# A new order for all engines, weighed values kept in the key tile, and eps added on VectorE

## The chip, the cores and the metric

The kernel runs on one Trainium2 chip, on all 8 cores. Each core takes one element of the batch of 8 and computes everything for it; the cores exchange nothing. The metric is the device time in microseconds of the slowest core. Three runs of the kernel before gave 191.51, 191.55 and 190.95 us: median 191.51.

## The reference

Two perceiver-like layers run one after the other on `x` (512 tokens of 256 features per core), with `ctx` (64 context rows of 256). The code cut to what is computed:

```python
# layer 0: cross attention and feed-forward, without layer norm
q, k, v = x @ Wq + bq, ctx @ Wk + bk, ctx @ Wv + bv        # 16 heads of 16
x = x + softmax(q k^T / 4) v @ Wo + bo
x = x + gelu(x @ W1 + b1) @ W2 + b2                        # 256 -> 1024 -> 256
# layer 1: causal self attention with rotary positions, on ln1(x)
h = ln1(x); q, k = rope(h @ sa_wq + b), rope(h @ sa_wk + b)
x = x + softmax(causal(q k^T / 4)) (h @ sa_wv + b) @ sa_wo + b
# "layer 2": cross attention with rotary positions, then feed-forward
h = ln2(x); q, k = rope(h @ ca_wq + b), rope(ctx @ ca_wk + b)
x = x + softmax(q k^T / 4) (ctx @ ca_wv + b) @ ca_wo + b
x = x + gelu(ln3(x) @ fc1_w + b) @ fc2_w + b
```

`ln` is (x - mean) / sqrt(var + 1e-5) * g + b. The kernel calls these three attentions layers 0, 1 and 2; layers 0 and 2 have a feed-forward.

## The kernel before

The 512 tokens are worked on as two halves (h = 0 and 1) of 256 tokens, and each half as two tiles of 128. A half goes through its own sequence of steps; half 1 of layer 1 also needs the keys and values of half 0, because the attention is causal. Nothing else joins the halves, so one half's matmuls can run while the other waits.

Matmuls that need accuracy are made of three products of float32r parts: every operand is split into a high part (a copy by ScalarE) and a low part (a subtraction by VectorE or POOL): weights in the step `wsplit`, turned activations in `turn`, the hidden layer in `hid`, and queries and keys in `hi` and `lo`. So each product of a tile by a 256 x 256 weight is six matmuls of 256 columns.

The steps of one attention half, in their order, are: layer norm (`stats`, `aggr`, `var`, `rstd`, `center`, `norm`; layers 1 and 2), `turn x` (transposes), `heads` (projections), `sine`, `rope`, `ropeadd`, `hi`, `lo`, `qflip` and `kflip` (transposes into the stacks of queries and keys), `peak` or `cpeak` (scores for the row maxima, VectorE reduces them), `shift` and `maxrow` (the maxima turned into a row and written into the query stack by a DMA of the SP queue), `score`, `dscore` or `cscore` (scores again, exponentials on ScalarE), `weigh` or `cweigh` (values weighed, on TensorE), a copy by ScalarE into the tile `out_t`, `tokens` and `scale` (back to token rows, divided by the sums), `turn a`, `rows` (output projection, added to the residual stream). A feed-forward half is `turn f`, eight `up` steps, eight `hid` steps and eight `down` steps of six matmuls each, and `out`.

`out_t` exists once. In layer 1 the step `weighed` (L1409) fills it group by group, and in the layers 0 and 2 `cweigh` (L1401); it is free again when the `tokens` steps have read it. The tile `key_split` holds the split keys until `kflip` (or `cflip` for the context's keys) has read them, and exists once too.

The order on each engine is not written out. `Plan.lay_down` lists the steps with what each needs and which buffers it holds. `Plan.order_steps` then plays the kernel through in time with a price for each step and engine (`KINDS`, `OTHERS`, `PE_TIME`, `CONST_TIME`), and each time an engine is free it takes the startable step with the highest priority: the longest way still to go, plus `FAVOUR` for half 0, plus `LEAN` for the kind and place, plus `NUDGE` for the single step. The result is a fixed program for each engine, which runs in that order on the chip with waits on semaphores; an engine whose next instruction waits does nothing else. The tables `LEAN` and `NUDGE` are numbers found by a search. `MOVED` names the steps whose engine is not the usual one (a split or a sum on the other one of VectorE and POOL, the second gelu of an `up` step on ScalarE in place of a copy by VectorE). `FILL` names steps ahead of which TensorE multiplies the identity with itself so many times (each is two matmul instructions in the profile); the result is not used. `LOADS` is the order of the loads on the SP queue; weights go through four `stage` buffers of 256 KB each, and a load waits there until its buffer's last split is done.

`var` adds eps on POOL (L1739), `rstd` takes the power -0.5 on POOL (L1744), and `norm` on VectorE (L1526) waits for it. The rotation of layer 2's context keys is `csine` on POOL (L1690, it needs the loads ctx_cos and ctx_sin), then `crope` (L1465) and `cadd` (L1469) on VectorE.

Of the kernel before, what the change touches and what calls it, by code (L numbers as in the profile page):

```python
# [81 lines left out]
    ("wload", "wq0", 0), ("const", "few_rows"), ("const", "ident"), ("wload", "x0", 0), ("const", "ctx"),  # L82
    ("wload", "w10", 2), ("const", "ck0"), ("wload", "x1", 0), ("const", "rope_sin"), ("wload", "w10", 3),
    ("wload", "wo1", 0), ("const", "ctx_rows1"), ("wload", "w20", 1), ("const", "ck1"), ("fetch", 0),
    ("const", "ctx_cos"), ("wload", "wk1", 0), ("wload", "w20", 3), ("fetch", 1), ("wload", "wo0", 0),
    ("wload", "w20", 0), ("const", "cv0"), ("wload", "w10", 1), ("const", "cv1"), ("wload", "w10", 0),
    ("wload", "wq1", 0), ("wload", "wv1", 0), ("wload", "co1", 0), ("const", "ctx_sin"), ("const", "rope_cos"),
    ("wload", "w20", 2), ("const", "cols"), ("const", "norm2"), ("const", "behind"), ("const", "norm1"),
    ("wload", "w11", 2), ("wload", "w21", 1), ("const", "rows_late"), ("wload", "w21", 0), ("wload", "w11", 0),
    ("wload", "w21", 2), ("wload", "w11", 3), ("wload", "w11", 1), ("const", "norm3"), ("wload", "w21", 3),  # L90
    ("wload", "cq1", 0),
# [1816 lines left out]
```

## Time and profile before

| | before |
|---|---|
| median of 3 runs | 191.51 us |
| the profiled execution, its own time | 191.73 us |
| its span, first to last instruction, slowest core | 190.1 us |
| spans of the 8 cores | 187.2 to 190.1 us |
| TensorE busy | 179.7 us (95%), 1560 matmuls |
| VectorE busy | 138.0 us (73%) |
| ScalarE busy | 116.6 us (61%) |
| POOL busy | 74.8 us (39%) |
| bytes moved by the loads' queue | 11.51 MB |

The profile page is of the slowest core. PE is TensorE's matmul pipe and PEld its weight loads, DVE is VectorE, ACT is ScalarE, SP issues all DMAs. Matmuls overlap in the pipe, so the durations of neighbours add up to more than the time that passes. Helper lines cover many steps: L1038 is every matmul that isn't a transpose, so such rows are told apart by their tiles. The front (to about 37 us) loads the weights and runs layer 0's attention, 37 to 70 is mostly layer 0's feed-forward, 70 to 131 layer 1, 131 to 161 layer 2's attention and from 161 on its feed-forward.

### The profile page before, as it was taken

The numbers are of one execution on the slowest core, as the hardware profiler recorded it, in microseconds if no ns is written. First come the engines' busy times: TensorE is split into PE (matmuls) and PEld (weight loads), VectorE is DVE, ScalarE is ACT, GpSimd is POOL, SyncE is SP. The second block draws the span as 40 slices with busy tenths as digits, with TensorE's granted clock in tenths as the row PEclk, the third lists the DMA queues.
The fourth block names the chain that finished last, engine by engine and source line by source line (L and its number), as shares of the span: only waits on it lengthen the run. The fifth ranks groups of instructions, "written<-read, shape, count | busy, mean of one in ns | idle before, by whom it ended". The sixth has DMA issues, their size and how long they took to land.

```text
span 190.1 us, 4185 instructions; the slowest of 8 cores (187.2 to 190.1 us)
## 1 busy us (share of the span) xinstructions
PE 179.7 (95%) x1560; PEld 156.1 (82%) x1560; DVE 138.0 (73%) x385; ACT 116.6 (61%) x248; POOL 74.8 (39%) x96
## 2 busy tenths in 40 slices
PE   7999998799999999998899999998999999999992
PEld 5889966499999998997777777776987886999992
DVE  5378965597178898999999997715998776586221
ACT  4379458784735459867987569794517548625440
POOL 5329740133873102497177312638613002321340
PEclk9999999999999999999999999999999999999999
DMA  5997593884000010402020000000000000000101
GB/s 118 253 281 183 177 211 113 184 221 186 0 0 3 0 55 0 114 3 103 15 76 33 5 2 3 4 0 3 0 0 7 0 3 3 2 0 3 55 0 55
DMA packets 7501, 11.77 MB, mean 62 GB/s; under 512 B 1493, under 2 KB 2874, under 8 KB 7482
## 3 DMA queue, kind: packets, MB, share of 16 engines
q1 hardware_dynamic: 7482, 11.51, 22.3%
q8 instruction: 12, 0.20, 0.4%
q14 instruction: 7, 0.06, 0.1%
HBM read 10.89 MB, written 0.52 MB: 60 GB/s over the span
## 4 chain that ended last, share of the span: by engine, by line
PE 60%; DMA 13%; DVE 11%; issue 5%; ACT 4%; POOL 4%; SPq 1%; POOLq 0%; DVEq 0%
PE bank L1038 52%; DMA stage<-in_wq 4%; DVE bank L1638 4%; DMA stage<-in_w 3%; PE bank L1171 3%; DMA stage<-in_wo 3%; DMA ctx_sin<-in_ctx_sin 2%; PE bank L1129 2%; DVE neg_max L1630 2%; POOL wo_lo L1733 1%; ACT kstack L1380 1%; PE bank L1212 1%; DMA qstack<-max_row 1%; DVE neg_max L1638 1%; PE bank L1274 1%
## 5 line engine op out<-in xcount | busy, mean ns | idle before, releaser
L1393 ACT ACTIVATE probs<-bank 128x512 f32<-128x512 f32 x56 | 29.2, 604 | 7.6 <-PE bank L1038 7.4
L1638 DVE CUSTOM_DVE_ANT_0 bank<-bank,behind 128x256 f32<-128x256 f32 (+3 forms) x64 | 29.1, 521 | 0.0
L1417 ACT ACTIVATE gelu<-bank,cols 128x256 f32<-128x256 f32 x32 | 15.1, 477 | 22.2 <-PE bank L1038 22.1
L1817 POOL TENSOR_SCALAR_AFFINE_SELECT probs<-probs 128x256 f32<-128x256 f32 (+1 forms) x24 | 11.9, 504 | 23.0 <-ACT probs L1393 22.6
L1810 POOL TENSOR_TENSOR hid_lo<-gelu,hid_hi 128x256 fp32r<-128x256 f32 x13 | 9.8, 752 | 24.8 <-DVE hid_hi L1666 13.1
L1038 PE MATMUL bank<-turned_hi,up_w_hi 128*128 128x256 f32 x64 | 18.5, 289 | 0.2 <-DVE turned_lo L1532 0.2
L1038 PE MATMUL bank<-down_w_hi,hid_hi 128*128 128x256 f32 x64 | 18.2, 285 | 0.0
L1038 PE MATMUL bank<-turned_hi,up_w_lo 128*128 128x256 f32 x64 | 18.1, 283 | 0.0
L1038 PE MATMUL bank<-turned_lo,up_w_hi 128*128 128x256 f32 x64 | 18.1, 282 | 0.0
L1038 PE MATMUL bank<-down_w_hi,hid_lo 128*128 128x256 f32 x64 | 18.0, 282 | 0.0
L1038 PE MATMUL bank<-down_w_lo,hid_hi 128*128 128x256 f32 x64 | 17.9, 280 | 0.0
L1038 PEld LDWEIGHTS bank<-qstack,kstack 128*128 128x128 f32 x96 | 12.3, 189 | 3.6 <-issue 3.2
L1038 PE MATMUL bank<-qstack,kstack 128*128 128x256 f32 (+1 forms) x96 | 14.5, 291 | 0.6 <-ACT kstack L1380 0.5
L1351 ACT ACTIVATE turned_hi<-bank 128x256 fp32r<-128x256 f32 x28 | 10.2, 392 | 7.1 <-PE bank L1129 7.0
L1038 PE MATMUL bank<-ident 128*128 128x128 f32 x102 | 14.5, 278 | 0.0
L1532 DVE TENSOR_TENSOR turned_lo<-bank,turned_hi 128x256 fp32r<-128x256 f32 x28 | 11.2, 416 | 4.1 <-ACT turned_hi L1351 3.9
L1038 PEld LDWEIGHTS bank<-ident 128*128 128x128 f32 x102 | 12.8, 191 | 1.3 <-issue 1.2
L1038 PE MATMUL bank<-kstack,qstack 128*128 128x256 f32 (+3 forms) x64 | 13.5, 341 | 0.3 <-issue 0.3
L1171 PE MATMUL bank<-ident,split 128*128 128x128 f32 x96 | 13.3, 277 | 0.3
L1038 PEld LDWEIGHTS bank<-turned_hi,up_w_hi 128*128 128x128 f32 x64 | 12.2, 190 | 0.6 <-DVE turned_lo L1532 0.6
L1171 PEld LDWEIGHTS bank<-ident,split 128*128 128x128 f32 x96 | 10.7, 141 | 2.1 <-DVE split L1604 0.9
L1672 DVE TENSOR_TENSOR hid_lo<-gelu,hid_hi 128x256 fp32r<-128x256 f32 x19 | 8.4, 443 | 5.5 <-ACT hid_hi L1417 5.1
(163 smaller groups left out, 508.9 us busy)
## 6 DMA issues: line engine op xcount, KB each, us to landing
stage<-in_w SPq DMA_DIRECT2D x16, 256.0 KB, 4.2
rows_bc<-in_rows SPq DMA_DIRECT2D x1, 896.0 KB, 6.7
norm_rows<-in_norm SPq DMA_DIRECT2D x3, 256.0 KB, 4.4
stage<-in_wq SPq DMA_DIRECT2D x2, 256.0 KB, 4.1
stage<-in_x SPq DMA_DIRECT2D x2, 256.0 KB, 4.6
ctx_ck<-in_ck SPq DMA_DIRECT2D x2, 256.0 KB, 4.8
stage<-in_wo SPq DMA_DIRECT2D x2, 256.0 KB, 5.0
stream<-in_x SPq DMA_DIRECT2D x2, 256.0 KB, 4.9
```

Source lines behind the costliest of these rows:

```text
L1038: return nc.tensor.matmul(out, stationary, moving, start=start, stop=stop, **kw)
L1129: last = nc.tensor.transpose(out[:, k * P:(k + 1) * P], src[:, k * P:(k + 1) * P], ident[:])
L1171: last = nc.tensor.transpose(out[:, n * P:(n + 1) * P], src[:, at:at + 2, :, :].rearrange("p h s e -> p (h s e)"), ident[:])
L1351: last = nc.scalar.activation(turned[h][0][:, :, i * P:(i + 1) * P], src[:, 0:D].rearrange("p (k n) -> p k n", k=KT), ACT.Copy)
L1393: last = nc.scalar.activation(probs[u][:], src[:], ACT.Exp, scale=SCALE)
L1417: last = nc.scalar.activation(into[:], src[:, 0:TH], ACT.Gelu_apprx_tanh, bias=col("b11" if l else "b10", c))
L1532: last = nc.vector.tensor_tensor(turned[h][1][:, :, at], src[:, 0:D].rearrange("p (k n) -> p k n", k=KT), turned[h][0][:, :, at].bitcast(F ...
L1630: last = nc.vector.tensor_reduce(neg_max[h][:, i, 8 * g:8 * g + 8], src[:].rearrange("p (a k) -> p a k", a=8), AX.X, ALU.max, negate=True)
L1638: last = nc.vector.tensor_tensor_reduce(scores, scores, behind[:, T - n_keys:], -1.0, 3e38, ALU.add, ALU.min, neg_max[h][:, i, 4 * g + j:4 ...
L1672: last = nc.vector.tensor_tensor(hid[u][1][:], gelu[u][:], hid[u][0][:].bitcast(F32), ALU.subtract)
L1810: last = nc.gpsimd.tensor_tensor(hid[u][1][:], gelu[u][:], hid[u][0][:].bitcast(F32), ALU.subtract)
L1817: last = nc.gpsimd.affine_select(out=t, in_=t, compare_op=ALU.is_ge, fill=0.0, base=0, pattern=[[0, len(entries)], [1, P]], channel_multip ...
```

## The change

Four things change together.

1. The tables of the order are new: `LOADS`, `FILL` (51 fills to 37), `MOVED`, `FAVOUR` (35.48 to 346.95), `LEAN` and `NUDGE`. `TAIL`, `HOP`, `PORT`, the steps and the buffers are the same. The split of work between engines changes by `MOVED`: weight splits on VectorE 12 to 7, bias sums on VectorE 7 to 4, low halves of the hidden layer on VectorE 19 to 23, second gelu passes on ScalarE 16 to 19, low halves of queries and keys on POOL 4 to 6.
2. The prices that the planner uses are new: 256 KB loads 0.9 to 1.1, the warm-up 0.001 to 3.3 on TensorE, maxima 0.075 to 0.13 each, and others; and matmuls in the first 6 us are priced double.
3. In layer 2, half 0, `cweigh` writes into the key tile instead of `out_t`, after all key flips of layer 1.
4. `var` is done by VectorE.

```diff
 LOADS = [
-    ("wload", "wq0", 0), ("const", "few_rows"), ("const", "ident"), ("wload", "x0", 0), ("const", "ctx"),
-    ("wload", "w10", 2), ("const", "ck0"), ("wload", "x1", 0), ("const", "rope_sin"), ("wload", "w10", 3),
-    ("wload", "wo1", 0), ("const", "ctx_rows1"), ("wload", "w20", 1), ("const", "ck1"), ("fetch", 0),
-    ("const", "ctx_cos"), ("wload", "wk1", 0), ("wload", "w20", 3), ("fetch", 1), ("wload", "wo0", 0),
-    ("wload", "w20", 0), ("const", "cv0"), ("wload", "w10", 1), ("const", "cv1"), ("wload", "w10", 0),
-    ("wload", "wq1", 0), ("wload", "wv1", 0), ("wload", "co1", 0), ("const", "ctx_sin"), ("const", "rope_cos"),
...
+    ("wload", "x0", 0), ("const", "ident"), ("const", "few_rows"), ("wload", "wq0", 0), ("const", "ctx"),
+    ("wload", "x1", 0), ("const", "ck0"), ("const", "ctx_sin"), ("const", "behind"), ("wload", "w20", 3),
+    ("const", "ctx_rows1"), ("wload", "wo0", 0), ("wload", "w10", 0), ("const", "ck1"), ("wload", "w10", 2),
+    ("const", "cv0"), ("wload", "w20", 1), ("wload", "wk1", 0), ("wload", "wv1", 0), ("wload", "wq1", 0),
+    ("const", "cv1"), ("fetch", 0), ("wload", "w10", 1), ("wload", "w20", 0), ("wload", "w10", 3),
+    ("wload", "co1", 0), ("const", "cols"), ("const", "ctx_cos"), ("const", "rope_sin"), ("const", "rope_cos"),
...
 FILL = {
-    ("cpeak", 0, 1, 0, 1): 4, ("cscore", 0, 1, 0): 3, ("cweigh", 2, 1, 0): 2, ("cweigh", 2, 1, 1): 2,
-    ("heads", 0, 0, 0): 6, ("heads", 2, 1, 1): 4, ("qflip", 1, 0, 1, 0): 4, ("qflip", 1, 1, 1, 0): 4,
-    ("rows", 2, 0, 0): 1, ("shift", 1, 0, 2): 1, ("shift", 2, 0, 0): 3, ("shift", 2, 1, 0): 1,
-    ("turn", "a", 0, 0, 0): 1, ("turn", "a", 2, 0, 1): 1, ("turn", "f", 2, 0, 0): 2, ("turn", "x", 1, 1, 0): 7,
-    ("turn", "x", 2, 1, 0): 5,
+    ("cpeak", 2, 0, 0, 0): 1, ("cscore", 2, 1, 0): 3, ("cweigh", 2, 0, 0): 1, ("cweigh", 2, 1, 0): 1,
+    ("cweigh", 2, 1, 1): 1, ("peak", 0, 2, 0): 4, ("qflip", 1, 0, 0, 0): 1, ("qflip", 1, 1, 0, 0): 2,
+    ("qflip", 2, 1, 0, 0): 1, ("shift", 0, 1, 0): 3, ("shift", 2, 0, 0): 4, ("shift", 2, 1, 0): 1,
+    ("tokens", 0, 0, 0): 3, ("turn", "x", 1, 1, 0): 9, ("turn", "x", 2, 1, 1): 2,
 }
...
-    "stats": [("dve", 0.34)], "aggr": [("dve", 0.15)], "var": [("pool", 0.18)],
-    "rstd": [("pool", 0.63)], "center": [("dve", 0.34)], "norm": [("dve", 0.34)],
+    "stats": [("dve", 0.34)], "aggr": [("dve", 0.15)], "var": [("dve", 0.08)],
+    "rstd": [("pool", 0.78)], "center": [("dve", 0.4)], "norm": [("dve", 0.4)],
...
+SLOW_UNTIL = 6.0
 SWITCH = 3.0
-FAVOUR = 35.48
+FAVOUR = 346.95
 
 LEAN = {
...
-    ("heads", (1, 0)): -752.9, ("heads", (1, 1)): 383.4, ("heads", (2, 0)): -8183.3, ("heads", (2, 1)): 187.6,
...
+    ("heads", (1, 1)): 25381.9, ("heads", (2, 0)): -5135.5, ("heads", (2, 1)): 643.8, ("hi", (0, 1)): -377.1,
...
+    ("stats", (1, 0)): 545.3, ("stats", (1, 1)): -192.8, ("stats", (2, 0)): -10639.6, ("stats", (2, 1)): -112.0,
...
-    ("turn", ("x", 2, 1)): -10.3, ("up", (0, 0)): -326.0, ("up", (0, 1)): -348.6, ("up", (2, 0)): -897.7,
-    ("up", (2, 1)): 262.5, ("values", (1, 0)): -2374.3, ("values", (1, 1)): -183.2, ("var", (1, 0)): 1638.8,
...
+    ("turn", ("x", 1, 1)): -269.9, ("turn", ("x", 2, 0)): 202.3, ("turn", ("x", 2, 1)): -119.7, ("up", (0, 0)): 310.3,
+    ("up", (2, 0)): -677.0, ("up", (2, 1)): 377.5, ("values", (1, 0)): -54.7, ("values", (1, 1)): 438.5,
...
+def weighed_pool(l, h):
+
+    return "key" if (l, h) == (2, 0) else "out_t"
...
             for w in range(2):
-                holds = {"out_t": [("pe", ("tokens", l, h, i)) for i in range(TPH)]} if w == 0 else {}
+                holds = {weighed_pool(l, h): [("pe", ("tokens", l, h, i)) for i in range(TPH)]} if w == 0 else {}
+                over_keys = [("kflip", 1, hh, t, g) for hh in range(HALVES) for t in range(TPH) for g in range(2)]
                 holds["bank_b"] = [("act", ("cweigh", l, h, w))]
-                bank(("cweigh", l, h, w), "act", deps=[("cscore", l, h, 2 * w + k) for k in range(2)] + [("cvals", l)],
+                bank(("cweigh", l, h, w), "act", deps=[("cscore", l, h, 2 * w + k) for k in range(2)] + [("cvals", l)]
+                     + (over_keys if weighed_pool(l, h) == "key" else []),
...
-                    t = price(s, part) + port_wait(e, s) + (COLD if e == "pe" and free[e] < now else 0.0)
+                    t = price(s, part) * (2 if e == "pe" and START + 1 < now < SLOW_UNTIL else 1) + port_wait(e, s) + (COLD if e == "pe" and free[e] < now else 0.0)
...
                     if w == 0:
-                        for read in readers_before("out_t", step):
+                        for read in readers_before(weighed_pool(l, h), step):
                             act.wait_ge(*read)
-                    u = unit("out_t", ("cweigh", l, h, 0))
                     for p, bank in enumerate((src, second_bank_of(step))):
-                        last = nc.scalar.activation(out_t[u][:, 2 * w + p, :], bank[:, 0:TH], ACT.Copy)
+                        last = nc.scalar.activation(weighed_tile(l, h)[:, 2 * w + p, :], bank[:, 0:TH], ACT.Copy)
...
+                elif kind == "var":
+                    _, n, h = step
+                    dve.wait_ge(*end_of("dve", ("aggr", n, h)))
+                    at = slice(TPH * h, TPH * (h + 1))
+                    last = nc.vector.tensor_scalar(inv_std[:, at, 0], moments[:, at, 1], EPS, None, ALU.add)
...
                 elif kind == "rstd":
                     _, n, h = step
-                    pool.wait_ge(*end_of("pool", ("var", n, h)))
+                    pool.wait_ge(*end_of("dve", ("var", n, h)))
```

`weighed_tile` gives the tile that `weighed_pool` names; for the key tile it is the same 128 x 1024 numbers seen as four groups of 256.

## Rows read from the trace of the kernel before

**Rows 1.** The page: span, busy time of the engines, granted clock in 40 slices

```profile
span 190.1 us, 4185 instructions; the slowest of 8 cores (187.2 to 190.1 us)
PE 179.7 (95%) x1560; PEld 156.1 (82%) x1560; DVE 138.0 (73%) x385; ACT 116.6 (61%) x248; POOL 74.8 (39%) x96
PEclk9999999999999999999999999999999999999999
```

**Rows 2.** The chain that ended last: start us, us, what

```profile
171.47 15.10 PE bank L1038 x126
```

**Rows 3.** TensorE's groups by form: busy us, mean ns | idle before

```profile
L1038 PE MATMUL bank<-down_w_hi,hid_hi 128*128 128x256 f32 x64 | 18.2, 285 | 0.0
...
L1038 PE MATMUL bank<-ident 128*128 128x128 f32 x102 | 14.5, 278 | 0.0
...
L1038 PE MATMUL bank<-warm_tile 128*128 128x256 f32 x8 | 3.8, 654 | 1.3 <-DVE few_rows L1443 1.3
...
L1038 PE MATMUL bank<-ctx_ck,ctx_t 128*128 128x256 f32 x8 | 2.1, 385 | 0.0
```

**Rows 4.** Busy time of each engine in five stretches; (x) counts instructions

```profile
core 1: us, PE busy (x) PEld busy (x) DVE busy (x) ACT busy (x) POOL busy (x), PEclk, DMA share, GB/s
0.00:37.00 37.00, 33.35 (x260) 27.21 (x260) 23.42 (x50) 23.12 (x47) 16.08 (x23) 1.00 0.74 189
...
70.00:95.00 25.00, 23.38 (x190) 21.47 (x189) 24.23 (x93) 20.55 (x39) 11.86 (x12) 1.00 0.16 49
95.00:131.00 36.00, 35.89 (x363) 26.16 (x362) 27.58 (x89) 27.05 (x59) 17.61 (x30) 1.00 0.06 17
131.00:161.00 30.00, 28.84 (x266) 23.63 (x263) 24.35 (x59) 15.83 (x36) 8.38 (x12) 1.00 0.01 2
161.00:187.00 26.00, 25.54 (x212) 25.27 (x212) 13.48 (x39) 11.40 (x27) 7.21 (x10) 1.00 0.03 11
```

**Rows 5.** TensorE's timeline, 131 to 161: start us, us, engine, line, out<-in

```profile
130.74 1.04 PE L1274 MATMUL bank<-ident,out_t 128*128 128x128 f32 x8
...
138.29 1.33 PE L1038 MATMUL bank<-ident 128*128 128x128 f32 x10
...
146.40 0.66 PE L1038 MATMUL bank<-probs,vctx 64*32 64x256 f32 x16
146.99 0.66 PE L1038 MATMUL bank<-kctx,qstack 128*128 128x128 f32 x4
```

**Rows 6.** The instructions on the tile key_split: ns min/median/max, first and last start

```profile
L1171 PE MATMUL bank<-ident,key_split x32: 272/273/300, 70.3 to 93.4; 128*128 128x128 f32 x32
```

**Rows 7.** All engines' timeline just before 37.25 us; [idle before <-releaser]

```profile
35.65 0.74 POOL L1690 TENSOR_TENSOR key_sin<-key_raw,ctx_sin 128x256 f32<-128x256 f32 x1 [9.99 <-DMA ctx_sin<-in_ctx_sin]
36.43 0.43 DVE L1465 TENSOR_TENSOR key_raw<-key_raw,ctx_cos 128x256 f32<-128x256 f32 x1 [1.72 <-POOL key_sin L1690]
36.77 0.42 DVE L1532 TENSOR_TENSOR turned_lo<-bank,turned_hi 128x256 fp32r<-128x256 f32 x1
...
37.25 0.39 PE L1038 MATMUL bank<-wo_hi,turned_hi 128*128 128x256 f32 x1 [1.32 <-DVE turned_lo L1532]
```

**Rows 8.** The layer norm's small steps: two lines' instructions, and one row of the waits

```profile
L1739 POOL TENSOR_SCALAR inv_std<-moments x6: 217/414/510, 56.7 to 168.3; 128x2 f32<-128x2 f32 x6
...
L1509 DVE BATCH_NORM_AGGREGATE moments<-stats x12: 147/162/182, 56.4 to 168.0; 128x2 f32<-128x6 f32 x12
...
DVE feed L1526 <- POOL inv_std L1744: 1.8, 3, 0.6
```

**Rows 9.** Splits of weights on POOL and on VectorE: ns min/median/max

```profile
L1733 POOL TENSOR_TENSOR up_w_lo<-stage,up_w_hi x4: 1275/1279/1286, 8.6 to 97.0; 128x512 fp32r<-128x512 f32 x4
...
L1497 DVE TENSOR_TENSOR up_w_lo<-stage,up_w_hi x4: 678/683/687, 33.2 to 116.1; 128x512 fp32r<-128x512 f32 x4
...
L1497 DVE TENSOR_TENSOR wk_lo<-stage,wk_hi x1: 1721/1721/1721, 19.6 to 19.6; 128x512 fp32r<-128x512 f32 x1
```

**Rows 10.** POOL's timeline at that split of wk

```profile
19.54 1.28 POOL L1733 TENSOR_TENSOR down_w_lo<-stage,down_w_hi 128x512 fp32r<-128x512 f32 x1
```

More of the change, by code:

```diff
@@ new lines @@
+    ("cflip", (2,)): -408.8, ("ckeys", (0,)): -265.1, ("ckeys", (2,)): 999.4, ("clear_kctx", (0,)): -516.1,
+    ("clear_kctx", (2,)): -98.5, ("clear_keys", (0,)): -0.7, ("clear_keys", (1,)): -61.5, ("clear_split", ()): 55.3,
+    ("clear_vals", (1,)): -330.1, ("clear_vals", (2,)): 374.4, ("const", "behind"): 115.0, ("const", "ck0"): -189.5,
+    ("const", "ck1"): 74.0, ("const", "cols"): 296.8, ("const", "ctx"): -225.0, ("const", "ctx_cos"): -10.8,
+    ("const", "cv0"): 44.6, ("const", "few_rows"): -303.6, ("const", "ident"): -71.5, ("const", "norm1"): 0.7,
@@ new lines @@
+    ("scale", (0, 0)): -47.5, ("scale", (0, 1)): 115.2, ("scale", (1, 0)): 1.5, ("scale", (1, 1)): -221.4,
+    ("scale", (2, 0)): 177.9, ("scale", (2, 1)): 233.0, ("score", (1, 1)): 130.2, ("shift", (0, 0)): 109.4,
+    ("shift", (0, 1)): -132.8, ("shift", (1, 0)): 414.7, ("shift", (1, 1)): 461.1, ("shift", (2, 0)): 499.4,
+    ("shift", (2, 1)): 3.4, ("sine", (1, 0)): -146.6, ("sine", (1, 1)): -270.0, ("sine", (2, 0)): -21.0,
+    ("sine", (2, 1)): 41.5, ("spread", "ctx0"): -2.1, ("spread", "early"): -675.1, ("spread", "q0"): 133.1,
@@ new lines @@
+    ("center", 3, 0, 1): -26.3, ("center", 3, 1, 0): 25.1, ("center", 3, 1, 1): 12.0, ("ckeys", 0): -70.8,
+    ("ckeys", 2): -2.9, ("clear_kctx", 0): -1.1, ("clear_kctx", 2): -48.2, ("clear_keys", 0): 17.2,
+    ("clear_keys", 1): 0.7, ("clear_split",): -0.3, ("clear_vals", 2): -52.9, ("const", "behind"): -4.5,
+    ("const", "ck0"): 27.3, ("const", "ck1"): 70.1, ("const", "cols"): -36.3, ("const", "ctx_cos"): 54.3,
+    ("const", "ctx_rows1"): -47.6, ("const", "ctx_sin"): -10.3, ("const", "cv0"): 6.0, ("const", "cv1"): 8.0,
@@ new lines @@
+    ("store", 1): -52.3, ("tokens", 0, 0, 0): 34.1, ("tokens", 0, 1, 0): 7.3, ("tokens", 0, 1, 1): -10.2,
+    ("tokens", 1, 0, 0): 2.0, ("tokens", 1, 0, 1): -75.3, ("tokens", 1, 1, 0): 3.8, ("tokens", 1, 1, 1): 0.7,
+    ("tokens", 2, 0, 0): 2.7, ("tokens", 2, 1, 0): 24.0, ("tokens", 2, 1, 1): -28.0, ("turn", "a", 0, 0, 0): 22.7,
[11 rows of a table added]
+    ("up", 2, 1, 4): 50.5, ("values", 1): 10.6, ("var", 1, 0): 80.6, ("var", 1, 1): -0.7, ("var", 2, 0): -3.2,
+    ("var", 2, 1): -15.0, ("var", 3, 0): 0.3, ("var", 3, 1): -2.5, ("warm",): -8.2, ("weigh", 0, 0, 0): -55.2,
@@ L925, in spread_into, with weighed_tile @@
                     "early": rows_bc[:, N_LATE_ROWS:, :].rearrange("p a b -> p (a b)")}[step[1]]
+        def weighed_tile(l, h):
+            if weighed_pool(l, h) == "key":
+                return key_split[unit("key", ("cweigh", l, h, 0))][:].rearrange("p h s e -> p (h s e)") \
+                    .rearrange("p (g n) -> p g n", g=GROUPS)
+            return out_t[unit("out_t", ("weighed", h, 0) if l == 1 else ("cweigh", l, h, 0))]
         def tokens_of(h, i):
@@ L1268, in _ @@
                         pe.wait_ge(*end)
-                    src = out_t[unit("out_t", ("weighed", h, 0) if l == 1 else ("cweigh", l, h, 0))]
+                    src = weighed_tile(l, h)
                     for read in readers_before("bank", step):
```

320 lines of the change are left out of this document (149 added, 171 removed), and 67 rows, old and new, of tables (LEAN, MOVED, NUDGE).

## The prediction

> **What bounds the kernel now.** I read the busy shares and the forty slices first, then the stretches between the places where the work changes character, then TensorE's timeline in the one stretch that looked loose, then the chain. TensorE is busy for 95% of the span at full granted clock [rows 1], so at first sight there is nothing to win. That share misleads here. A matmul of 256 columns holds TensorE for about 0.12 us when others stand behind it (126 of them in 15.10 us at the end of the chain [rows 2]), while its row gives 0.28 us of duration [rows 3], so a queue with holes still looks busy. What counts is how many matmuls a stretch holds. The last one is dense: 212 in 26 us, 0.12 us each [rows 4]. The one before, 131 to 161, where both halves go through the last layer's cross attention, holds 266 in 30 us, but not all are work [rows 4]. Its blocks of ten, for example, are fills: products of the identity with itself that only keep TensorE busy [rows 5].
>
> That stretch priced: 42 of the 51 x 2 fill matmuls lie in it (the table FILL names 21 pairs for the last layer; 102 in all [rows 3]). Ten take 1.33 us with the last one's tail, 0.112 us each without it [rows 5], so 4.7 us are filling. Four weighing blocks of 16 take 0.59 us each until the next starts, 2.4 us [rows 5]. The other 160 matmuls at 0.117 are 18.7 us. Together 25.8 of 30: 4.2 us stand empty, 8.9 us with the fills. Just behind follow both feed-forward halves of the last layer, 192 matmuls, 23 us of work that waits for almost nothing. Half 1 begins its own way (values back to token rows) at 130.74 [rows 5], and from 171.47 on only feed-forward work remains [rows 2]. So **the loose part is that half 0's feed-forward is not there while half 1's attention has holes**. The other loose parts are the front (260 matmuls in 37 us) and the DVE-bound stretch 70 to 95 (DVE 24.2 of 25 us) [rows 4].
>
> **The change part by part.**
>
> *Order and fills.* FILL falls from 51 to 37 pairs: 14 to 6 in layer 0, 16 to 16 in layer 1, 21 to 15 in the last. That is 28 matmuls x 0.112 = 3.1 us less, worth something only where the wait behind them is gone too. Bounds 0 and -3.1.
>
> *Last layer.* Favour for half 0 goes from 35 to 347, feed-forward of half 0 is leaned down (up at -677) and that of half 1 up (+378), so half 0's attention is meant to run early and its feed-forward to fill. It can win at most the 8.9 us. The new table still orders 15 pairs of fills there, 3.4 us, among them three before half 1's scores, so holes are expected to stay: I take the 6 pairs saved (-1.3) and a third of the empty 4.2 us (-1.4), together -2.7; bounds 0 and -8.9.
>
> *Weighed values in the key tile.* This costs no instruction. It only matters if half 0's weighing comes before half 1's layer-1 values have left the one out_t tile; before, the last of those left at 130.74 and half 0 weighed at 146.40 [rows 5]. Now ScalarE waits there for the key flips of both halves, with half 1's exponentials queued behind it. TensorE's last key flip starts at 93.4 [rows 6]; half 0 would have to be 53 us earlier to feel it. Zero; if the flips were last, one block of eight transposes, 1.04 [rows 5].
>
> *Front.* At 37.25 TensorE waits 1.32 us for turned_lo on VectorE, which stood behind the context keys' rotation, itself behind POOL's product, which waited 9.99 us for the ctx_sin load [rows 7]. ctx_sin moves from 29th to 8th in the load order, but ctx_cos, wanted by the same product, from 16th to 28th. The table now prices a 256 KB load at 1.1 instead of 0.9; the front moves 189 GB/s [rows 4], 1.39 us per 256 KB, so the old places were too hopeful and the new ones less so. Fills fall by 16 x 0.112 = 1.8 us; with the stall that is -3.1 at most, +1.3 if ctx_cos only repeats the stall on top. The front also waits for weights, so I take half the gain, -1.5.
>
> *Eps on VectorE.* Six POOL instructions (median 0.414) become six on VectorE, where the nearest, also 128x2, takes 0.162; VectorE waited up to 0.6 for the inverse root, three times [rows 8]. 0.25 saved where a layer norm is on the path, perhaps once: -0.3; bounds -0.8 (three times) and +1.0 (six extra instructions on a full VectorE).
>
> *Work moved between engines.* Splits of weights on VectorE fall from 12 to 7: 5 x 0.683 = 3.4 us less on VectorE, 5 x 1.279 = 6.4 more on POOL [rows 9]. Three bias sums also go to POOL, four hidden-layer subtractions and three key copies to VectorE; I take those at zero, as both signs occur. POOL is 39% busy [rows 1], but the two engines get in each other's way: wk_lo took 1.721 us against 0.683, 1.04 longer, with POOL's split of 19.54 to 20.82 beside it [rows 9, 10]. On POOL come five splits, three sums and two subtractions of low halves, four hidden ones leave: six operations more, between 0 and 6 x 1.04 = 6.2 us. I take +0.5, near the low end, because the four up_w_lo splits beside it all took 0.68 [rows 9].
>
> The Trainium skill ("SBUF — State Buffer", Who interferes with whom) says that a VectorE instruction with two SBUF inputs and a GpSimd instruction that reads SBUF exclude each other for the whole instruction, which speaks against moving splits to POOL. The wk_lo row agrees; by that rule at its worst the sum would be about 6 us higher, which is a rival below.
>
> *Sum.* -2.7 - 1.5 - 0.3 + 0.5 = -4.0. The profiled execution took 191.73 us (span 190.1 and 1.6 around it), 0.2 above the median 191.51 of the three runs. 191.73 - 4.0 = 187.7; against the median 187.5, which I forecast.
>
> **Rivals.**
>
> *Half 0 goes first and half 1 ends later (slower).* The end hangs on half 1. Half 0's attention put ahead of half 1's weighing is 58 matmuls of flips, peaks, shifts and scores x 0.112 and two weighing blocks of 0.59: 7.7 us in 95 to 131, where TensorE shows 35.89 of 36 and VectorE 27.6 [rows 4]. If half 1's way from 130.74 to 171.47 [rows 2, 5] stays 40.7 us because its own waits (score row by DMA, layer norms) make it that long, the end moves by +7.7. Then only 96 instead of 126 matmuls remain behind it, -3.6. With front, eps and port: 191.73 + 7.7 - 3.6 - 1.5 - 0.3 + 0.5 = 194.5. It decides from where half 1's way shrinks by less than 4.1 us. For it: three fills before half 1's scores. Against: those 40.7 us contain the 8.9 us and half 0's work itself.
>
> *Nothing moves where it matters.* Heads of half 0's last layer lean at -5135, its statistics at -10640, so they could come as late as before. Then front -1.0 and port +0.5: 191.2, within 0.3% of the median.
>
> *All holes filled.* 8.9 instead of 2.7: 181.3.
>
> *POOL in VectorE's way.* If each of the six added POOL operations costs what wk_lo lost, on the path: 6.2 instead of 0.5, which makes 193.2. For it: the wk_lo row. Against: the four rows at 0.68 [rows 9].
>
> *The clock falls.* All slices show full clock, and a hole of 1.32 us without fills cost none [rows 1, 7]. If 28 fills fewer let it fall to 1.2 GHz, the price is in the start: eight float32 products of 256 columns keep TensorE busy for 3.8 us as warm-ups and for 2.1 later [rows 3], 1.8 times as long. One stretch of 5 us then takes 9, and the forecast becomes 191.5; two make it 195.5. The Trainium skill ("TensorE: Matmul & The Clock Gate", What's actually happening) holds that half rate is the default and activity lifts it; no run here shows a fall so far.
>
> **How the numbers follow.** About 0.3%, 0.6 us, is what a measurement of this kernel can tell from no change. Forecast as summed, 185 to 190.9: 0.54. All holes filled: 0.10. Nothing moves: 0.11. Half 1 later: 0.16. POOL in the way: 0.04. Clock: 0.05, of which 0.02 within the bound and 0.03 slower. So faster 0.64, same 0.13, slower 0.23. The range runs from 183.8, between the forecast and all holes filled (0.08 below), to 193.0, between no change and half 1 later (0.12 above).
>
> **What would show it.** Right: half 0's weighing in the last layer before half 1's layer-1 values leave, feed-forward matmuls of half 0 between half 1's scores and projections, fewer than 96 up and down matmuls after the last layer-norm turn, the wait at 37 us gone. Wrong: 100 or more matmuls still behind the last turn; new waits of TensorE for a score row or a layer norm of half 1; VectorE operations stretched beside POOL's splits; a granted clock below 1. A front as long as 37 us before the first feed-forward would void the -1.5.

## The result, and the profile after

The changed kernel takes 191.14 us (median) against 191.56 of the kernel before; the ratio is 0.9948 with a 95% interval of 0.9924 to 0.9972, and 0.9941 (0.9917 to 0.9965) when it was measured again on another chip. The medians are of all runs, while the ratios, and the means over runs further down, leave out those in which the cores of one die were slowed at a lower granted clock; without them the changed kernel's median is 190.57 us. That is about 1.0 us gained where 4.0 were forecast. The profiled execution took 191.85 us, its slowest core's span is 190.1, as before.

First the page of the changed kernel, the lines that answer to [rows 1]: 28 matmuls fewer, TensorE's share down by three points, POOL's up by five, and the clock still full.

```profile
span 190.1 us, 4114 instructions; the slowest of 8 cores (184.7 to 190.1 us)
PE 175.0 (92%) x1532; PEld 151.7 (80%) x1532; DVE 136.9 (72%) x380; ACT 115.4 (61%) x248; POOL 84.2 (44%) x101
PEclk9999999999999999999999999999999999999998
```

The first line holds the first surprise: the cores now lie 5.4 us apart, 2.9 before [rows 1], and the time is that of the slowest. A second profile of the changed kernel (a_again) has them 2.1 apart, 186.2 to 188.3, so one profile's spread says little. So I read the starts of four pieces of work from TensorE's timeline of every core: the first feed-forward matmul, the first scores of layer 1, the first projection of the last layer, its first feed-forward. On the slowest core of the kernel before (core 1):

```profile
40.47 0.38 PE L1038 MATMUL bank<-turned_hi,up_w_hi 128*128 128x256 f32 x1
...
89.06 0.36 PE L1038 MATMUL bank<-qstack,kstack 128*128 128x256 f32 x1 [0.53 <-ACT kstack L1380]
...
127.84 0.33 PE L1038 MATMUL bank<-cq_hi,turned_hi 128*128 128x256 f32 x1
...
161.02 0.38 PE L1038 MATMUL bank<-turned_hi,up_w_hi 128*128 128x256 f32 x1 [0.17 <-DVE turned_lo L1532]
```

and on the slowest of the changed kernel (core 4):

```profile
40.93 0.39 PE L1056 MATMUL bank<-turned_hi,up_w_hi 128*128 128x256 f32 x1
...
91.01 0.36 PE L1056 MATMUL bank<-qstack,kstack 128*128 128x256 f32 x1
...
128.34 0.33 PE L1056 MATMUL bank<-cq_hi,turned_hi 128*128 128x256 f32 x1
...
161.12 0.39 PE L1056 MATMUL bank<-turned_hi,up_w_hi 128*128 128x256 f32 x1
```

These four starts and that of the last matmul cut the execution into a front and four stages. Medians over the eight cores of the two profiled executions, in us (the front also with its earliest and latest core):

| stage | before | changed | difference |
|---|---|---|---|
| front, to the first feed-forward matmul | 38.8 (37.6 to 40.5) | 37.9 (35.5 to 40.9) | -1.0, latest core +0.5 |
| to the first scores of layer 1 | 48.59 | 50.19 | **+1.60** |
| to the first projection of the last layer | 38.78 | 37.31 | **-1.47** |
| to its first feed-forward matmul | 33.19 | 32.77 | -0.42 |
| to the last matmul | 25.25 | 25.13 | -0.12 |

Behind the front the cores repeat a stage almost to the hundredth, so one profile prices an edit there to 0.1 us; the way to the first scores of layer 1 is the exception in the changed kernel, up to 51.3 on single cores. The front differs from core to core and from run to run: in the second profile of the changed kernel it takes 37.0 to 38.4. Over the runs of the second measurement the mean core went from 188.90 to 187.27 (-1.63), the slowest from 190.08 to 188.77 (-1.31).

The stretch that I took to be loose looks the same as in [rows 4]: 258 matmuls instead of 266 between 131 and 161, VectorE as busy as it was.

```profile
core 4: us, PE busy (x) PEld busy (x) DVE busy (x) ACT busy (x) POOL busy (x), PEclk, DMA share, GB/s
...
95.00:131.00 36.00, 35.82 (x364) 25.91 (x363) 28.83 (x91) 30.39 (x66) 21.31 (x31) 1.00 0.13 39
131.00:161.00 30.00, 28.51 (x258) 22.94 (x256) 24.02 (x62) 15.69 (x37) 7.57 (x8) 1.00 0.01 2
161.00:187.00 26.00, 25.53 (x214) 25.20 (x212) 13.89 (x39) 12.77 (x31) 5.28 (x7) 1.00 0.04 12
```

TensorE's timeline of that stretch, beside [rows 5]: half 1's values go back at 131.23 (130.74 before), half 0 weighs at 145.09 (146.40), and the key tile is read at 150.13.

```profile
131.23 1.04 PE L1292 MATMUL bank<-ident,out_t 128*128 128x128 f32 x8
...
138.57 1.11 PE L1056 MATMUL bank<-ident 128*128 128x128 f32 x8
...
145.09 0.67 PE L1056 MATMUL bank<-probs,vctx 64*32 64x256 f32 x16 [0.24 <-ACT probs L1411]
...
150.13 1.04 PE L1292 MATMUL bank<-ident,key_split 128*128 128x128 f32 x8
```

And the chain ends as in [rows 2], with the same 126 matmuls behind the last layer norm:

```profile
171.56 14.98 PE bank L1056 x126
```

Half 0's last layer did not move ahead of half 1's layer 1. out_t was free 13 us before half 0 wanted a tile, so the new place of its values is never felt; with out_t in its stead the planner finds the same order on every engine.

### The profile page after: what moved, and what is told of

It is laid out like the page before. It is cut to its first block, busy times and chain, and to the rows that moved or that the text cites. A ratio compares the mean times of both kernels' runs of the same rounds, so it can differ in the third digit from the quotient of the medians.

```text
span 190.1 us, 4114 instructions; the slowest of 8 cores (184.7 to 190.1 us)
## 1 busy us (share of the span) xinstructions
PE 175.0 (92%) x1532; PEld 151.7 (80%) x1532; DVE 136.9 (72%) x380; ACT 115.4 (61%) x248; POOL 84.2 (44%) x101
## 4 chain that ended last, share of the span: by engine, by line
PE 65%; ACT 10%; DMA 8%; DVE 7%; issue 4%; SPq 2%; POOL 1%
PE bank L1056 55%; PE bank L1189 5%; DMA ctx_ck<-in_ck 4%; ACT kstack L1398 3%; DMA ctx_cv<-in_cv 2%; PE bank L1147 2%; SPq L815 2%; PE bank L1292 2%; ACT probs L1411 2%; DMA ctx_cos<-in_ctx_cos 2%; ACT qstack L1390 1%; DVE neg_max L1652 1%; DMA qstack<-max_row 1%; PE bank L1230 1%; DVE key_split L1629 1%
## 5 line engine op out<-in xcount | busy, mean ns | idle before, releaser
L1411 ACT ACTIVATE probs<-bank 128x512 f32<-128x512 f32 x56 | 29.7, 601 | 8.3 <-PE bank L1056 8.2
L1660 DVE CUSTOM_DVE_ANT_0 bank<-bank,behind 128x384 f32<-128x384 f32 (+3 forms) x64 | 29.2, 521 | 0.0
L1827 POOL TENSOR_TENSOR hid_lo<-gelu,hid_hi 128x256 fp32r<-128x256 f32 x9 | 6.8, 759 | 25.5 <-ACT hid_hi L1434 19.9
L1834 POOL TENSOR_SCALAR_AFFINE_SELECT probs<-probs 128x256 f32<-128x256 f32 (+1 forms) x24 | 11.4, 490 | 12.9 <-ACT probs L1411 12.5
L1694 DVE TENSOR_TENSOR hid_lo<-gelu,hid_hi 128x256 fp32r<-128x256 f32 x23 | 9.8, 425 | 8.6 <-ACT hid_hi L1434 8.1
L1056 PE MATMUL bank<-kstack,qstack 128*128 128x384 f32 (+3 forms) x64 | 14.3, 343 | 0.5 <-ACT qstack L1390 0.4
L1390 ACT ACTIVATE qstack<-bank 128x512 fp32r<-128x512 f32 x15 | 8.8, 600 | 9.3 <-PE bank L1189 9.2
L1056 PEld LDWEIGHTS bank<-turned_lo,up_w_hi 128*128 128x128 f32 x64 | 12.2, 191 | 0.0
L1056 PEld LDWEIGHTS bank<-turned_hi,up_w_lo 128*128 128x128 f32 x64 | 12.2, 190 | 0.0
```

Source lines behind the costliest of these rows:

```text
L1056: return nc.tensor.matmul(out, stationary, moving, start=start, stop=stop, **kw)
L1390: last = nc.scalar.activation(qstack[h][:, 4 * g:4 * g + 4, t * P:(t + 1) * P], src[:].rearrange("p (a n) -> p a n", a=4), ACT.Copy)
L1411: last = nc.scalar.activation(probs[u][:], src[:], ACT.Exp, scale=SCALE)
L1660: last = nc.vector.tensor_tensor_reduce(scores, scores, behind[:, T - n_keys:], -1.0, 3e38, ALU.add, ALU.min, neg_max[h][:, i, 4 * g + j:4 ...
L1694: last = nc.vector.tensor_tensor(hid[u][1][:], gelu[u][:], hid[u][0][:].bitcast(F32), ALU.subtract)
L1827: last = nc.gpsimd.tensor_tensor(hid[u][1][:], gelu[u][:], hid[u][0][:].bitcast(F32), ALU.subtract)
```

## The experiments

**The last layer: moved for good.** What I took the change to do, tried by taking out the one lean that keeps half 0's last layer norm back; the planner then finds the order behind it anew, with all other leans as they are.

```diff
 LEAN = {
...
-    ("stats", (1, 0)): 545.3, ("stats", (1, 1)): -192.8, ("stats", (2, 0)): -10639.6, ("stats", (2, 1)): -112.0,
+    ("stats", (1, 0)): 545.3, ("stats", (1, 1)): -192.8, ("stats", (2, 1)): -112.0,
...
```

> The changed kernel without the one entry that leans the statistics of half 0's last layer norm by -10640, the order found anew: half 0's last layer norm and its projections now stand ahead of half 1's last weighing blocks and its values' way back to token rows. This is what my prediction took the change to do. If the holes are filled by it: time 181 to 188 us. If half 1 then ends later (my rival: half 1's own way keeps its length): 194 us or more, with half 1's first values back to token rows about 3 to 7 us later, and half 0's feed-forward hardly earlier.

Ratio 1.0712 (1.0661 to 1.0762), 205.95 us. Core 2: the values of half 1's layer 1 go back at 132.16, where the changed kernel's core 2 has 127.96; counted from each one's first scores of layer 1 (85.75 and 87.76) that is 6.2 us later. In the chain (start us, us, what), half 1's last scores and weighing lie in a block of 104 matmuls, 53 of them half 0's feed-forward; and exactly 96 are left behind half 1's last layer norm, as the rival "half 1 ends later" had it.

```profile
132.16 1.06 PE L1292 MATMUL bank<-ident,out_t 128*128 128x128 f32 x8
```

```profile
161.73 10.05 PE bank L1056 x104
...
183.67 13.21 PE bank L1056 x96
```

The first projection comes 3.0 us earlier (34.30 instead of 37.31 behind the scores), the first feed-forward of half 0 0.6 later, and the last stage takes 39.9 instead of 25.1. Feed-forward work of half 0 that TensorE can do at any time was put ahead of half 1's path, and half 1's waits (3.3 us for one layer norm) came after it. The rival "half 1 ends later" is shown as the price of this move in this order, nearly four times as high as I had it (14.9 us on the mean core against the changed kernel, 7.7 - 3.6 = 4.1 forecast). Part of the price is the clock's, which I had not put into that rival. Behind holes core 2's TensorE is busy for all of two stretches at a granted clock (the number behind POOL's) below 1:

```profile
156.00:162.00 6.00, 6.00 (x38) 5.96 (x37) 2.70 (x5) 3.36 (x6) 0.74 (x1) 0.67 0.00 0
...
184.00:190.00 6.00, 6.00 (x40) 6.00 (x40) 1.86 (x5) 2.63 (x6) 0.74 (x1) 0.73 0.01 3
```

By these two rows I estimate its part at 6 x 0.33 + 6 x 0.27 = 3.6 us; about 11 are left for the order itself. Other orders that move half 0 forward, with the other leans searched for again, were not tried.

**Are fills worth 0.112 us each?** Five edits of the table FILL alone. None left, in either kernel:

```diff
-FILL = { ... }
+FILL = {}
```

> The changed kernel with an empty table of fills: same order on every engine, 74 identity products fewer (37 pairs). Theory A, the fills stand where TensorE waits anyway: the time stays within 0.5 us of the changed kernel's 191.1, and TensorE's idle time grows by about what the fills took, 74 x 0.112 = 8.3 us. Theory B, the pricing of my prediction (a fill saved is worth 0.112 where its wait is gone, which I took for all six pairs saved in the last layer): the time falls, by up to 8.3 us, and by 3.4 for the last layer's 15 pairs alone. Theory C, the fills hold the clock up: the granted clock falls below 1 in the stretches where they stood, and the time rises by microseconds.

> The kernel before with an empty table of fills: 102 identity products fewer, same order. Theory A (they stand in waits): within 0.5 us of 191.56. Theory B (0.112 each): down by up to 11.4 us, 4.7 for the 42 of the stretch 131 to 161. Theory C (they hold the clock): granted clock below 1 and microseconds slower.

Ratios 1.0126 (1.0095 to 1.0156) and 1.0180 (1.0152 to 1.0208): 2.2 and 3.3 us slower than the kernel before, and so the changed kernel loses about 3.5 us without its fills. Theory C holds. Two stretches of core 2, first without fills:

```profile
70.00:83.00 13.00, 10.42 (x75) 9.71 (x75) 10.68 (x44) 7.70 (x15) 6.09 (x5) 0.87 0.22 83
131.00:145.00 14.00, 12.25 (x94) 9.37 (x93) 10.58 (x28) 5.91 (x14) 3.86 (x4) 0.76 0.01 2
```

then with them:

```profile
70.00:83.00 13.00, 12.03 (x106) 11.72 (x103) 11.57 (x42) 8.83 (x17) 6.43 (x6) 1.00 0.25 83
131.00:145.00 14.00, 13.41 (x123) 10.84 (x122) 11.90 (x29) 7.30 (x18) 3.87 (x4) 1.00 0.01 2
```

The granted clock falls to 0.87 and 0.76. The Trainium skill ("TensorE: Matmul & The Clock Gate", What's actually happening) has half rate as the default that activity lifts; these rows agree.

Not every core loses clock, and the others price the fills themselves. Core 0 of the kernel before, from the last layer's first projection to its first feed-forward matmul, without and with its 42 products:

```profile
125.66:158.64 32.98, 27.36 (x263) 20.98 (x262) 25.41 (x61) 17.50 (x40) 10.88 (x15) 1.00 0.01 2
126.31:159.52 33.21, 32.00 (x305) 26.07 (x304) 25.33 (x61) 17.44 (x40) 10.86 (x15) 1.00 0.01 2
```

and the changed kernel from the first feed-forward matmul to the first scores of layer 1, without (core 5) and with its 28 products (core 3):

```profile
37.10:87.28 50.18, 45.20 (x374) 43.58 (x373) 41.31 (x119) 27.68 (x60) 25.95 (x20) 1.00 0.08 28
38.55:88.73 50.18, 47.92 (x402) 46.81 (x401) 41.30 (x119) 27.70 (x60) 25.95 (x20) 1.00 0.09 33
```

At full clock 42 products less are worth 0.2 us, not 42 x 0.112 = 4.7, and 28 less nothing: there theory A holds, the fills stand where TensorE waits anyway.

Then the last layer's fills by number and place: before's 21 pairs in the changed kernel, the changed kernel's 15 in the one before, and 7 instead of 15 in the changed one.

> The changed kernel with the last layer's fills as the kernel before has them (21 pairs at its nine places instead of 15 pairs), order unchanged. My prediction gave 12 products fewer a gain of 1.3 us. Theory B (that pricing): the time rises by about 1.3 us, to 192. Theory A (the last layer's way is set by half 1's waits, and fills stand in them): within 0.4 us of the changed kernel, 190.7 to 191.1.

> The kernel before with the changed kernel's 15 pairs of fills in the last layer in place of its own 21 pairs, nothing else. My pricing: 12 products x 0.112 = 1.3 us less between the first projection of the last layer (33.18 us until its first feed-forward matmul) and the end. Rival: the way of half 1 in the last layer sets that stretch, fills stand in its waits, within 0.2 us of 33.18. If the clock needs the six pairs, it gets longer, with a granted clock below 1 in 131 to 161 us.

> The changed kernel with 7 pairs of fills in the last layer instead of 15, all others kept. If a fill there costs its 0.112 us: 16 products fewer, 1.8 us less in the 32.78 us between the last layer's first projection and its first feed-forward matmul. If the fills hold the clock: granted clock below 1 in 131 to 161 us and a longer stretch. If they stand in waits and the rest holds the clock: 32.8 as before.

The stage they stand in: 34.75 instead of 32.77 (12 products more, +1.98 with every core at full clock, where 0.112 each says 1.3); 34.07 instead of 33.19 on the cores at full clock (12 fewer, +0.88); 32.78 instead of 32.77 (16 fewer, nothing, clock 1.00 there). The ratios are 1.0077, 1.0085 and 0.9940. So the number of fills says nothing, and the place decides: fills in their waits are free, and moved ones cost more than their own time. Why the moved ones cost so much (that they stand ahead of what half 1 needs) is my reading; no fill was tried alone.

**The front, part by part.** One load moved in the queue of either kernel, and the six pairs ahead of the first projection taken from the kernel before or given to the changed one:

```diff
+        sp = self.program["sp"]
+        sp.remove(("const", "ctx_sin"))
+        sp.insert(sp.index(("const", "ctx_cos")) + 1, ("const", "ctx_sin"))
...
 FILL = {
-    ("heads", 0, 0, 0): 6, ("heads", 2, 1, 1): 4, ("qflip", 1, 0, 1, 0): 4, ("qflip", 1, 1, 1, 0): 4,
+    ("heads", 2, 1, 1): 4, ("qflip", 1, 0, 1, 0): 4, ("qflip", 1, 1, 1, 0): 4,
...
```

> The kernel before with one load moved: ctx_sin from the 29th place to the one right behind ctx_cos, all else in the same order. Theory A, the stall of 1.32 us for the rotated context keys delays every core: the first feed-forward matmul comes about 1.3 us earlier on every core, the time is about 190.2 us. Rival, weights are late next: within 0.4 us of 191.56.

> The kernel before without its 6 pairs of fills ahead of the first projection, all other fills kept. Theory A (these fills hold the clock through the first wait for weights): TensorE idles about 1.3 to 2 us more in 5 to 10 us, one or two of eight cores show a granted clock of 0.65 to 0.8 in 10 to 15 us, and the slowest core comes 0.5 to 1.5 us later, time about 193 us. Rival (they are no more than waiting): within 0.3 us of the kernel before.

Ratios 0.9933 (0.9905 to 0.9961) and 0.9963 (0.9943 to 0.9983). POOL's product with ctx_sin now starts at 26.3 instead of 35.65 [rows 7]:

```profile
L1693 POOL TENSOR_TENSOR key_sin<-key_raw,ctx_sin x1: 744/744/744, 26.3 to 26.3; 128x256 f32<-128x256 f32 x1
```

The stall was worth 1.03 us on the mean core, 1.3 on the slowest. The fills cost 0.83 on the mean core, and without them all eight cores still show 1.00; theory A, that they save the late ones, fell.

> The changed kernel with one load moved in the load queue: ctx_cos from the 28th place to the one right behind ctx_sin, all else in the same order. Theory A, the front of the slowest cores waits for this load (the slowest core of the changed kernel shows POOL waiting 1.74 us and VectorE 2.02 us for it, and TensorE 1.08 and 0.77 us behind them): the first feed-forward matmul of the late cores comes 1.0 to 1.8 us earlier, the spread over the cores falls from 5.4 to about 4 us, the time is about 190 us. Rival, the front waits for weights and any other load only takes the next place: the first feed-forward matmul stays where it is, time within 0.4 us of 191.1.

> The changed kernel with one entry more in the table of fills, the one that the kernel before has ahead of its first projection (6 pairs, 12 identity products); the order is unchanged. Theory A, the late cores of the changed kernel lose the granted clock behind the empty 2 us ahead of the first projection (0.77 and 0.66 in the stretch of 10 to 15 us on one core in eight): with the fills every core is at 1.00 there, no core loses about 1.5 us, and the slowest core comes 0.5 to 1 us earlier, the time near 190.3 us. Rival, the fills stand in the way where the weights are there in time: 12 x 0.112 = 1.3 us later on every core, time about 192.4 us.

> Both at once: ctx_cos right behind ctx_sin in the load queue, and the 6 pairs of fills ahead of the first projection. If the late cores' front is made of the wait for ctx_cos and of the clock that falls behind the first hole, both are gone: spread of the slowest over the mean core about 1 us instead of 1.8, time about 189.5 us. If weights are late whatever their order, it stays at about 190.7 us.

Ratios 0.9927 (0.9903 to 0.9951), 0.9976 (0.9947 to 1.0004) and 0.9938 (0.9906 to 0.9970). The fills cost the changed kernel 0.3 us on the mean core too, although every core then shows 1.00 in 10 to 15 us: my theory A fell here as well. Alone, the moved load cannot be told from the changed kernel; with the fills in both, moving ctx_cos takes 0.4 off the mean and 0.7 off the slowest core (the last two), the second no more than its scatter. What it removes is the stall of [rows 7] under another name; on core 4 of the changed kernel the load is issued at 30.81 and TensorE waits 1.08 us at its end:

```profile
30.81 0.43 SPq L815 DMA_DIRECT2D ctx_cos<-in_ctx_cos  x1
...
35.43 0.74 POOL L1712 TENSOR_TENSOR key_sin<-key_raw,ctx_sin 128x256 f32<-128x256 f32 x1 [1.74 <-issue]
36.20 0.43 DVE L1482 TENSOR_TENSOR key_raw<-key_raw,ctx_cos 128x256 f32<-128x256 f32 x1 [2.02 <-POOL key_sin L1712]
36.55 0.42 DVE L1681 TENSOR_TENSOR stream<-bank,stream 128x256 f32<-128x256 f32 x1
...
37.02 0.44 PE L1147 MATMUL bank<-ident,stream 128*128 128x128 f32 x2 [1.08 <-DVE stream L1681]
```

A late core also loses clock. On core 1 TensorE goes short of work at 25 to 30 us, and the next five run at 0.68:

```profile
25.00:30.00 5.00, 4.13 (x51) 2.77 (x50) 1.27 (x3) 2.49 (x8) 1.27 (x1) 1.00 0.90 226
30.00:35.00 5.00, 3.54 (x28) 2.52 (x28) 2.22 (x7) 3.98 (x9) 3.21 (x3) 0.68 0.84 201
```

> The changed kernel as it is, beside the kernel before on the same chip, for the spans of all cores. Theory A (the work behind the front takes the same, the front of most cores is shorter, that of the late cores is not): the mean over the cores falls by about 2 us and the slowest core's by about 1 us. Rival (the gain is the same everywhere): mean and slowest core fall by the same.

Mean -1.63, slowest -1.31: a difference of 0.3, no more than the scatter of these runs. What does show is the distance of the slowest core from the mean one: 1.5 us here and 1.8 in the first measurement, against 1.0 to 1.4 in the kernel before on five chips.

**Eps.** The additions back on POOL, each just ahead of its inverse root.

```diff
-                    last = nc.vector.tensor_scalar(inv_std[:, at, 0], moments[:, at, 1], EPS, None, ALU.add)
...
+                    last = nc.gpsimd.tensor_scalar(inv_std[:, at, 0], moments[:, at, 1], EPS, None, ALU.add)
```

> The changed kernel with the six additions of eps back on POOL, each just ahead of its inverse root, nothing else moved. My prediction: 0.25 us of latency per layer norm, 0.3 us in all, so 0.3 us slower than the changed kernel (190.9 to 191.4). Rival, no layer norm is on the path that sets the end by that much: within 0.1 us. If VectorE is short of time, it gets faster, by up to 1.0 us.

Ratio 0.9970 (0.9934 to 1.0006), too wide to tell. By stages, with the additions on POOL: 37.55 instead of 37.31 to the last layer's first projection, and 32.66 instead of 32.77 behind it. So the move to VectorE gains 0.24 us in one stage, loses 0.11 in the next, and is worth 0.13.

**Work between VectorE and POOL.** Five splits back on VectorE, and, apart from that, two rotary sums of layer 1.

```diff
+BACK = [("wsplit", "w10", 0), ("wsplit", "w21", 1), ("wsplit", "w21", 2), ("wsplit", "w11", 2), ("wsplit", "w11", 3)]
...
+        for s in BACK:
+            MOVED[s] = "dve"
+            self.program["pool"].remove(s)
+            later = [n for n, x in enumerate(self.program["dve"]) if self.at["dve", x] >= self.at["pool", s]]
+            self.program["dve"].insert(later[0], s)
...
```

> The changed kernel with five splits of weights (w10 piece 0, w21 pieces 1 and 2, w11 pieces 2 and 3) back on VectorE, where the kernel before has them, each put in at the time that it had on POOL; nothing else moved. VectorE has 5 x 0.68 = 3.4 us more, POOL 6.4 less. If POOL's splits are in VectorE's way (my +0.5, at worst 6.2): 0.5 us faster or more. If VectorE is the engine that the stretch from 70 to 110 us hangs on: up to 2.7 us slower (four of the five lie there). If neither is on the path: within 0.3 us.

Ratio 1.0101 (1.0071 to 1.0132). The stage with four of the five takes 38.50 instead of 37.31, +1.19. The mean core loses 2.0 us against the changed kernel; the other three stages lose at most 0.2 in the profile, so the rest should lie in the front, where the fifth stands. Core 2's stage with the splits on VectorE:

```profile
87.70:126.20 38.50, 37.70 (x357) 27.31 (x357) 33.19 (x112) 32.79 (x70) 19.59 (x30) 1.00 0.16 50
```

and on POOL, in the changed kernel:

```profile
87.70:125.10 37.40, 36.94 (x359) 27.39 (x357) 31.25 (x107) 32.90 (x70) 23.16 (x34) 1.00 0.16 52
```

TensorE shows 98 to 99% busy in either, and still the stage is 1.2 us longer where VectorE has 1.9 us more to do. With the 0.24 of the eps additions that makes 1.43 of the 1.47 us that the change gained there. It is the price of the splits where they were put in; other places in VectorE's queue were not tried.

> The changed kernel with two rotary sums of half 0 in layer 1 back on VectorE, where the kernel before has them (each 0.68 us there, 1.33 on POOL); nothing else moved. Theory A, the rotary sum on POOL stretches VectorE's subtraction of the key's low half from 0.42 to 1.43 us, and TensorE's flips wait for it: the way from the first feed-forward matmul to the first scores of layer 1 falls from 50.15 us by about 1.0, the time is about 189.7 us. Rival, VectorE then does the sums itself and is as late as before: within 0.3 us.

Ratio 0.9924 (0.9896 to 0.9952); the way to the first scores of layer 1 falls from 50.19 to 49.4, theory A with 0.8 instead of 1.0. VectorE and POOL of the changed kernel (core 3) at that place:

```profile
67.42 0.42 DVE L1626 TENSOR_TENSOR split<-raw,split 128x256 f32<-128x256 f32 x1
67.76 1.51 DVE L1629 TENSOR_TENSOR key_split<-raw,key_split 128x256 f32<-128x256 f32 x1
...
67.65 1.33 POOL L1789 TENSOR_TENSOR raw<-feed,sine 128x512 f32<-128x512 f32 x1 [1.54 <-DVE sine L1447]
```

and VectorE with the sum on its own queue (core 2):

```profile
66.38 0.42 DVE L1635 TENSOR_TENSOR split<-raw,split 128x256 f32<-128x256 f32 x1
66.72 0.42 DVE L1638 TENSOR_TENSOR key_split<-raw,key_split 128x256 f32<-128x256 f32 x1
```

The subtraction starts 0.11 us behind POOL's sum, ends 0.29 behind the sum's end, and takes 1.51 instead of 0.42. The Trainium skill ("SBUF — State Buffer", Who interferes with whom) has a VectorE instruction with two SBUF inputs and a GpSimd instruction that reads SBUF shut each other out for a whole instruction; these rows agree.

TensorE pays for it. What it waits for that tile (us in all, times, longest), in the changed kernel and with the sums on VectorE:

```profile
PE bank L1189 <- DVE key_split L1629: 1.9, 2, 1.0
...
PE bank L1198 <- DVE key_split L1638: 0.7, 2, 0.5
```

**What follows, put together.** The kernel before with its two edits of the front and no new order; the changed kernel with the sums on VectorE and ctx_cos early; the same with cv1 right behind cv0.

> The kernel before with ctx_sin loaded right behind ctx_cos and without the 6 pairs of fills ahead of the first projection, its order otherwise untouched. Alone the two took 1.03 and 0.83 us off the mean core and 1.3 and 0.8 off the slowest. If they add up: 1.9 us off the mean core, time about 189.7 us, ratio 0.990, below the changed kernel. If the loads are late next, so that only one of them counts: ratio 0.993 to 0.996.

> The two rotary sums on VectorE and ctx_cos loaded right behind ctx_sin, all else as in the changed kernel. If both effects stand and add up: 1.0 us from the sums and 0.3 to 0.6 from the load, about 189.2 us, 1.2% under the kernel before. If the sums bring nothing: about 190.4.

> The version with the two rotary sums on VectorE and ctx_cos loaded early, with ctx_cv of the last layer (cv1) also moved up, right behind cv0. Late cores waited 0.3 to 1.2 us for it. Expected ratio 0.986 to 0.989, about 189.3 us; if a weight that it overtakes is late instead, 0.989 to 0.992.

Ratios 0.9921 (0.9893 to 0.9948), 0.9890 (0.9859 to 0.9922) and 0.9824 (0.9788 to 0.9860). The first takes 1.52 us off the mean core, where the two edits alone took 1.03 and 0.83. The last runs in 188.08 us, 3.5 under the kernel before on that chip, and beats both kernels. The two versions with the sums ran on different chips, so how much of the step between them is cv1's is not shown. In the last one's profile the slowest and the fastest core lie 1.3 us apart:

```profile
core 0: 184.4 us, clock 0.997
...
core 5: 185.7 us, clock 1.000
```

Two small edits with the old order (1.52 us off the mean core) bring as much as the whole change (1.63).

## Why the prediction was wrong

In its order, us on the mean core:

| step | forecast | measured | from |
|---|---|---|---|
| last layer, with its fills | -2.7 | -0.65 | last two stages -0.54, eps taken out |
| key tile | 0 | 0 | never waited for; same order without it |
| front | -1.5 | -1.2 | -1.63 less the four stages (-0.41) |
| eps | -0.3 | -0.13 | a_varpool |
| between engines: splits | +0.5 for all moves | -1.2 | a_splits |
| between engines: rotary sums | in the same +0.5 | +0.8 | a_rope |
| left over to the first scores of layer 1 | none | +0.8 | +1.60 less the sums' 0.8 |

**The step that failed is the last layer's "a third of the empty 4.2 us (-1.4)" with "the 6 pairs saved (-1.3)".** I read from FAVOUR and the leans of the feed-forward that half 0's attention would run early. Half 0's own layer norm and projections lean the other way by 10639 and 5135, and a_early0 shows that the first of them is what holds it: with it in place, the rows of the changed kernel show the old order. So the two terms of -2.7 measured -0.65 together, and what makes up the -0.65 is open. I had this as the rival "nothing moves where it matters", with 0.11. Its time, 191.2, came out by luck: it had -1.0 for the front and +0.5 for the work between engines and nothing else, where -1.2, splits of -1.2 and +1.6 on the way to layer 1's first scores partly cancel. Nor were the holes to be had for a third by that move: a_early0 makes it, and half 1 pays.

**Fills** were priced by count where only the place matters. I took the 0.112 for a price whenever a fill went; a_fill2, b_fill2 and a_half2 gave +1.98, +0.88 and 0 for 12 more, 12 fewer and 16 fewer, and b_nofill -0.2 for all 42 where the clock held. The -1.3 for six pairs was not there to be had.

**The front** was right in its mechanism. In the kernel before its parts are the stall (-1.0) and 12 fills (-0.8), -1.5 together; the bound "ctx_cos only repeats the stall" came true on the late cores, for about 0.4 on the mean core. What the step lacked is that the time is the slowest core's.

**Between the engines** the sign failed for the splits. TensorE's 35.89 of 36 in 95 to 131 [rows 4] let me count VectorE's relief for nothing, although I had said that a queue with holes looks busy. And counting moves net, as so many more and fewer of a kind, hid the two sums that went to POOL in layer 1 behind two that left it in the last. The rival "POOL in VectorE's way" was right for one place and 0.8 us. The other +0.8 of that stage is open. Six fill products more stand in it (28 instead of 22), but a_nofill takes all 28 out and the stage stays at 50.2 where the clock holds; whether they count once the sums are on VectorE was not tried.

**The clock** was given 0.05, and the edit made by the change did not bring it down as a whole. It does fall on single late cores in the front, and on most cores once all fills go (two of eight keep 1.00 from end to end in b_nofill).

## What to carry to other kernels

Measure an edit of an ordered program by stages, from the start of one piece of work to the start of the next, and the front core by core: the slowest core's wait for a load can eat part of what the mean core gains. List moved operations by place, never net by kind, and look for each at what the other engine that shares its reads does in that very microsecond. A fill is priced by the wait it stands in; look for a core that keeps its clock without it.

## What was not expected of the hardware

- Late loads set part of the front of the late cores: with ctx_cos and cv1 moved up (and the sums, which come later), the eight fronts run from 35.9 to 37.3 us, against 35.5 to 40.9 and 37.0 to 38.4 in the two profiles of the changed kernel. That is one profile on another chip; over its six runs the slowest core lies 1.0 us behind the mean one, against 1.5 and 1.8.
- Without fills the clock falls within the tuned kernel (0.76 in 131 to 145 on core 2 of the changed one), on some cores and not on others; with 16 products fewer in the last layer it held at 1.00 there on all eight.
- On one chip some cores showed 0.91 to 0.95 in 40 to 60 us, behind no hole, with TensorE busy for all of it, in both kernels' variants. Its cause is open. Such rows, of core 1 in the run with the sums moved and ctx_cos early:

```profile
40.00:60.00 20.00, 20.00 (x162) 19.98 (x161) 12.53 (x34) 9.34 (x24) 9.54 (x6) 0.91 0.01 2
...
47.00:55.00 8.00, 8.00 (x62) 8.00 (x61) 5.37 (x15) 3.21 (x9) 3.63 (x2) 0.81 0.00 0
```

The second row lies inside the first: 0.81 throughout, then 1.00 again from 56 us. Without fills, 137 to 142 us on core 2 of the changed kernel shows 0.50, so this is a fall of another kind.
